# Layer 0's bias products off TensorE, zeros up to its gather, and another order of tiles and transfers in a four-layer graph kernel

## The edit

- `layer0_biases` goes. b1 of layer 0 is turned by one product into ten columns and added by VectorE with a relu behind it; b2 becomes a 26th row of `s20` against a row of ones in `maf`, so the spread product adds it.
- The zeros before the degrees are 5 in place of 7, those behind them 10 in place of 8, and they now stand right ahead of the gather; eps is spread behind it.
- `layer0_hidden` takes one group at a time, and the halves of tile 2 stand between its groups. `a1_split(3)` and `(4)` stand around `layer0_spread`, `a1_split(5)` behind tiles 6 and 7.
- Tile 1 is asked for ahead of layer 0's W1 weights, tile 2 ahead of its W2; the late nodes go by ScalarE's queue; W1 and b1 of layer 1 are asked for ahead of tiles 7 and 0.
- The rounded and low parts of layer 1's b1 are made by ScalarE and GpSimd in rows 0 and 32; the sum `xb` goes from VectorE to GpSimd. `split_lo(6)` and `(7)` move behind `x1` of steps 5 and 6 of the loop over blocks.

```diff
-LOWS = [3, 4, 5, 6, 7, 0, 1, 2]
+HIGHS = [1, 3, 4, 5, 2, 6, 7, 0]
+LOWS = [3, 4, 5, 0, 1, 2, 6, 7]
...
             nodes(EARLY, x_in)
+            tile(1)
             sp_.dma_start(w0[:, 0:G0 * E0], t_in["w10"]).then_inc(w10_in, 16)
-            tile(1)
-            nodes(LATE, x_late_in)
+            tile(2)
             sp_.dma_start(w0[:, G0 * E0:], t_in["w20"]).then_inc(w20_in, 16)
-            tile(2)
             nodes([0], x_first_in)
-            for j in (3, 4, 5, 6, 7, 0):
+            for j in (3, 4, 5, 6):
                 tile(j)
...
-            def layer0_biases():
-
-                pe.wait_ge(ones_ready, 1)
-                mm(hid[1][:, 0:G0 * C0 * N0], in0[0:G0 * C0, at_b1:at_b1 + P], in0[0:G0 * C0, at_sel:at_sel + G0 * C0 * N0],
-                   start=True, stop=False)
-                mm(acc2[0][0:N0, :], ones[0:1, 0:N0], in0[0:1, at_b2:at_b2 + HALF], start=True, stop=False)
-                mm(acc2[1][0:N0, 0:D], ones[0:1, 0:N0], in0[0:1, at_b2 + HALF:at_b2 + G0 * D], start=True, stop=False)
+            def layer0_bias():
+
+                pe.wait_ge(l0_b1_in, 16)
+                mm(mlp[:, D + 1:D + 1 + G0 * C0], b1rows[:, :], in0[0:G0 * C0, begin["eye"]:begin["eye"] + G0 * C0],
+                   start=True, stop=True).then_inc(l0_b1_mm, 1)
...
             pe.wait_ge(still_ready, 1)
-            keep_busy(turn, 7)
+            keep_busy(turn, 5)
+            layer0_degrees()
+            keep_busy(turn, 10)
+            layer0_gather()
+            layer0_bias()
             spread_eps()
-            layer0_degrees()
-            keep_busy(turn, 8)
-            layer0_biases()
-            layer0_gather()
-            a1_tile(1)
-            layer0_hidden()
+            a1_tile(1, 0)
+            a1_tile(1, 1)
+            layer0_hidden(0)
+            layer0_hidden(1)
+            a1_tile(2, 0)
+            for g in range(2, G0):
+                layer0_hidden(g)
+            a1_tile(2, 1)
             pe.wait_ge(eps_ready, 1)
             for k in EARLY:
                 eps_tile(k)
             layer0_support()
-            a1_tile(2)
+            a1_split(3)
+            layer0_spread()
+            a1_split(4)
             for k in LATE:
                 eps_tile(k)
-            layer0_spread()
-            for j in SPLIT:
-                a1_split(j)
-            a1_tile(6)
-            a1_tile(7)
+            for j in (6, 7):
+                a1_tile(j, 0)
+                a1_tile(j, 1)
+            a1_split(5)
             eps_tile(0)
...
             for k in LATE:
                 relu1(k)
-            for j in (1, 2):
-                split_hi(j)
...
+            act.wait_ge(w1_in, 48)
+            a(w1H[:, :], w1[:, :], ACT.Copy).then_inc(w1_hi, 1)
+            act.wait_ge(b1_clear, 1)
+            a(b1R[0:1, :], b1in[0:1, :], ACT.Copy).then_inc(b1_done, 1)
+            a(b1hi[LOROW:, :], b1in[LOROW:, :], ACT.Copy).then_inc(w1_hi, 1)
...
-            v.tensor_scalar(h10[:].rearrange("p i n -> p (i n)"), hid[1][:, 0:G0 * C0 * N0], 0.0, None, ALU.max
-                            ).then_inc(l0_h10, 1)
-            add_tile(0)
+            v.tensor_tensor(h10[:], hid[1][:, 0:G0 * C0 * N0].rearrange("p (i n) -> p i n", n=N0), along(b10, N0), ALU.add
+                            ).then_inc(l0_biased, 1)
+            dve.wait_ge(l0_biased, 1)
+            v.tensor_scalar(h10[:], h10[:], 0.0, None, ALU.max).then_inc(l0_h10, 1)
...
-            split_lo(6)
-            dve.wait_ge(w1_hi, 2)
-            v.tensor_tensor(w1L[:, :], w1[:, :], w1H[:, :].bitcast(F32), ALU.subtract)
-            v.tensor_scalar(b1lo[:, :], b1hi[:, :].bitcast(F32), b1sign[:, :], None, ALU.mult).then_inc(w_ready, 1)
-            split_lo(7)
-            dve.wait_ge(w_ready, 1)
-            dve.wait_ge(b1_clear, 1)
-            v.scalar_tensor_tensor(b1R[0:2, :], b1in[:, :], ident[0:2, 1:2], b1lo[:, :], ALU.mult, ALU.add).then_inc(w_ready, 1)
...
-            v.tensor_tensor(by_block(xb[:, :]), by_block(x[:, :]), over(b2bc, NB), ALU.add).then_inc(xb_done, 1)
...
                 if k < 2:
+                    split_lo(k + 1)
+                if k in (5, 6):
                     split_lo(k + 1)
...
+            pool.wait_ge(w1_hi, 2)
+            pool.wait_ge(ln1_pow, 3)
+            gp.tensor_tensor(b1R[LOROW:LOROW + 1, :], b1in[LOROW:, :], b1hi[LOROW:, :].bitcast(F32), ALU.subtract).then_inc(b1_done, 1)
+            pool.wait_ge(b1_done, 2)
+            pool.wait_ge(x_ready, 1)
+            pool.wait_ge(w_in, 32)
+            gp.tensor_tensor(by_block(xb[:, :]), by_block(x[:, :]), over(b2bc, NB), ALU.add).then_inc(xb_done, 1)
+            pool.wait_ge(xb_done, 1)
```

More of the change, by code:

```diff
@@ L28 @@
 ROWS0 = 32
+LOROW = 32
 LN_EPS, RMS_EPS = 1e-5, 1e-6
@@ L31 @@
           [3, 4, 5, 9, 10, 11]]
-FIELDS = {"x": D, "adj": N0, "eye": N0, "pairs": G0 * N0, "member": G0, "fusion": G0, "b2": G0 * D,
-          "select": G0 * C0 * N0, "b1": P}
+FIELDS = {"x": D, "adj": N0, "eye": N0, "pairs": G0 * N0, "member": G0, "fusion": G0, "b1": P, "b2": G0 * D,
+          "select": G0 * C0 * N0}
 ORDER = [*range(1, NB), 0]
@@ L98, in build @@
         b2bc, b3bc = (rows[:, HID + k * D:HID + (k + 1) * D] for k in range(2))
-        ident, epsI, eps, eps1 = sb("ident", [P, P]), sb("epsI", [P, P]), sb("eps", [P, 1]), sb("eps1", [1, 1])
-        b1in, b1hi, b1lo = sb("b1in", [2, HID]), sb("b1hi", [2, HID], F32R), sb("b1lo", [2, HID])
-        b1R, onesR, b1sign = sb("b1R", [P, HID], F32R), sb("onesR", [P, P], F32R), sb("b1sign", [2, 1])
+        ident, epsI, eps1 = sb("ident", [P, P]), sb("epsI", [P, P]), sb("eps1", [1, 1])
+        turned = sb("turned", [P, 1 + G0 * C0])
+        eps, b10 = turned[:, 0:1], turned[:, 1:]
+        b1in, b1hi = sb("b1in", [LOROW + 1, HID]), sb("b1hi", [LOROW + 1, HID], F32R)
+        b1R, onesR = sb("b1R", [P, HID], F32R), sb("onesR", [P, P], F32R)
         still = sb("still", [P, HALF], F32R)
@@ L114, in build @@
         nm3, ve3, rs3, rd3 = (sb(s, [P, NB]) for s in ("nm3", "ve3", "rs3", "rd3"))
-        in0 = sb("in0", [ROWS0, sum(FIELDS.values())])
-        at, field = 0, {}
+        at, begin = 0, {}
         for name, wide in FIELDS.items():
-            field[name] = in0[0:N0, at:at + wide]
+            begin[name] = at
             at += wide
+        in0, b1rows = sb("in0", [N0, begin["b1"]]), sb("b1rows", [G0 * C0, P])
+        field = {s: in0[:, begin[s]:begin[s] + wide] for s, wide in FIELDS.items() if begin[s] < begin["b1"]}
         x25, adj0, eye0, member, fus = (field[s] for s in ("x", "adj", "eye", "member", "fusion"))
@@ L125, in build @@
         a0 = sb("a0", [N0, N0])
-        ma, mas, maf, dd = (sb(s, [N0, G0, N0]) for s in ("ma", "mas", "maf", "dd"))
+        ma, mas, dd = (sb(s, [N0, G0, N0]) for s in ("ma", "mas", "dd"))
+        maf = sb("maf", [ROWS0, G0, N0])
         st0, mv0 = sb("st0", [N0, 6]), sb("mv0", [N0, 2])
@@ L132, in build @@
         gts, h10 = sb("gts", [P, G0, N0]), sb("h10", [P, G0 * C0, N0])
-        s20, o0 = sb("s20", [N0, G0, D]), sb("o0", [N0, G0 + 1, D])
+        s20, o0 = sb("s20", [ROWS0, G0, D]), sb("o0", [N0, G0 + 1, D])
         in0_in, x_in, w10_in, w20_in, small_in = (sem(s) for s in ("in0_in", "x_in", "w10_in", "w20_in", "small_in"))
@@ L146, in build @@
         ones_ready, w1_hi, still_ready = sem("ones_ready"), sem("w1_hi"), sem("still_ready")
-        b1_clear = sem("b1_clear")
+        b1_clear, b1_done = sem("b1_clear"), sem("b1_done")
+        b2_in, maf_ones, l0_biased = sem("b2_in"), sem("maf_ones"), sem("l0_h1_biased")
+        l0_b1_in, l0_b1_mm = sem("l0_b1_in"), sem("l0_b1_mm")
         const_ready, eps_ready, w_ready = sem("const_ready"), sem("eps_ready"), sem("weights_ready")
@@ L201, in nodes @@
                               t_in["x"][ks[0] * P:(ks[-1] + 1) * P, :].rearrange("(k p) d -> p k d", p=P)).then_inc(sem, 16)
-            sp_.dma_start(in0[:, :], t_in["in0"]).then_inc(in0_in, 16)
+            sp_.dma_start(in0[:, :], t_in["in0"][0:N0, 0:begin["b1"]]).then_inc(in0_in, 16)
             nodes(EARLY, x_in)
+            tile(1)
             sp_.dma_start(w0[:, 0:G0 * E0], t_in["w10"]).then_inc(w10_in, 16)
-            tile(1)
-            nodes(LATE, x_late_in)
+            tile(2)
             sp_.dma_start(w0[:, G0 * E0:], t_in["w20"]).then_inc(w20_in, 16)
-            tile(2)
             nodes([0], x_first_in)
-            for j in (3, 4, 5, 6, 7, 0):
+            for j in (3, 4, 5, 6):
                 tile(j)
             sp_.dma_start(w1[:, :], t_in["L1_gnn_W1"]).then_inc(w1_in, 16)
-            sp_.dma_start(b1in[:, :], t_in["L1_gnn_b1"].partition_broadcast(2)).then_inc(w1_in, 16)
+            for row in (0, LOROW):
+                sp_.dma_start(b1in[row:row + 1, :], t_in["L1_gnn_b1"].partition_broadcast(1)).then_inc(w1_in, 16)
+            for j in (7, 0):
+                tile(j)
             sp_.dma_start(rows[:, 0:HID + D], t_in["rows"][0:HID + D].partition_broadcast(P)).then_inc(w_in, 16)
@@ L238, in split_mm, with a1_tile @@
```

(135 more changed lines are left out.)

## The computation

```
h = relu(layernorm(x)); x[:25] += sum_g norm_w[g] * conv(conv(h_g, W1[g], b1[g]), W2[g], b2[g])   # 5 groups of the 25 nodes
      conv(x, W, b) = relu(D^-1/2 (A+I) D^-1/2 (x W) + b)       # A: the group's part of adj
h = relu(layernorm(x)); agg = eps*h + adj @ h                   # layer 1: adj is 1024x1024
      x += silu(rmsnorm(agg @ W1 + b1) * w) @ W2 + b2           # W1 128x512, W2 512x128
h = relu(layernorm(x)); x += softplus(xn Ws + (I - S_out adj S_in) xn Wn)    # layer 2
h = relu(layernorm(x)); x += relu(D adj D (h W^T + b))          # layer 3
```

## The kernel as it stood

| | before |
|---|---|
| time, median of 3 runs | 105.5 us (105.5 to 105.68) |
| profiled execution, own time | 105.76 us |
| span of its slowest core (core 6) | 103.9 us |
| spans of the eight cores | 100.6 to 103.9 us |
| busy TensorE / VectorE / ScalarE / GpSimd | 91.8 / 74.0 / 51.6 / 32.1 us |
| mean granted clock of the cores | 0.940 to 0.966 |
| one `split_lo` subtraction, mean | 1208 ns |

### Its profile

The page is one execution under the profiler, slowest core; times in us unless marked ns, Lnnn a source line. Parts: engine busy times, 40 slices in busy tenths (PEclk is TensorE's granted clock), DMA queues, the critical chain, the costliest instruction groups (busy, mean ns, idle before and its releaser), DMA issues.

```text
span 103.9 us, 1556 instructions; the slowest of 8 cores (100.6 to 103.9 us)
## 1 busy us (share of the span) xinstructions
PE 91.8 (88%) x473; PEld 70.4 (68%) x473; DVE 74.0 (71%) x255; ACT 51.6 (50%) x120; POOL 32.1 (31%) x54
## 2 busy tenths in 40 slices
PE   4999999999999987999399599999999889869950
PEld 3684569875885534679198298888889558748930
DVE  5472370717697989996999998888616969944491
ACT  3434006999000951660715857676556896570310
POOL 0052021000005000796662344422300389388000
PEclk9999955559999999999999999999999999999996
DMA  2999999999600000000000000000000000000033
GB/s 69 161 247 294 321 357 340 323 326 224 163 29 0 0 0 0 0 0 0 3 0 0 0 6 0 3 0 0 0 6 0 0 0 0 0 0 9 0 101 101
DMA packets 4384, 8.01 MB, mean 77 GB/s; under 512 B 373, under 2 KB 2678, under 8 KB 4376
## 3 DMA queue, kind: packets, MB, share of 16 engines
q1 hardware_dynamic: 4230, 7.84, 25.8%
q10 hardware_dynamic: 146, 0.07, 0.3%
HBM read 7.38 MB, written 0.52 MB: 76 GB/s over the span
## 4 chain that ended last, share of the span: by engine, by line
PE 57%; DVE 24%; issue 8%; ACT 5%; POOL 3%; DVEq 0%; ACTq 0%
PE turn L231 7%; PE acc L238 6%; PE acc L235 5%; PE acc L236 5%; PE mlp L354 5%; PE acc L245 4%; PE hid L293 4%; DVE rowsum L697 3%; PE turn L303 3%; DVE adjL L686 3%; POOL rs L1042 3%; PE acc L260 2%; DVE u L888 2%; PE acc L335 2%; PE turn L344 2%
## 5 line engine op out<-in xcount | busy, mean ns | idle before, releaser
L235 PE MATMUL acc<-adjH,v2H 128*128 128x512 f32 (+1 forms) x46 | 17.5, 380 | 2.2 <-ACT v2H L577 1.8
L238 PE MATMUL acc<-adjH,v2L 128*128 128x512 f32 (+1 forms) x46 | 16.7, 362 | 0.8 <-DVE v2L L875 0.8
L1042 POOL TENSOR_TENSOR rs<-ve,power 128x2 f32<-128x2 f32 (+3 forms) x7 | 6.5, 931 | 32.4 <-DVE ve L711 22.7
L236 PE MATMUL acc<-adjL,v2H 128*128 128x512 f32 (+1 forms) x46 | 16.2, 353 | 0.0
L532 ACT ACTIVATE h<-x,sh,rs 128x128 f32<-128x128 f32 x8 | 3.4, 483 | 17.2 <-DVE sh L718 17.2
L235 PEld LDWEIGHTS acc<-adjH,v2H 128*128 128x128 f32 x46 | 8.7, 189 | 4.1 <-ACT v2H L577 2.2
L231 PE MATMUL turn<-still 128*128 128x512 f32 x25 | 10.1, 562 | 1.5 <-DVE still L726 1.5
L238 PEld LDWEIGHTS acc<-adjH,v2L 128*128 128x128 f32 x46 | 8.6, 188 | 3.3 <-DVE v2L L875 1.2
L354 PE MATMUL mlp<-weights,sT 128*128 128x128 f32 x64 | 8.8, 281 | 1.7 <-DVE x L915 1.7
L354 PEld LDWEIGHTS mlp<-weights,sT 128*128 128x128 f32 x64 | 7.8, 191 | 3.5 <-issue 2.1
L245 PE MATMUL acc<-raw,h 128*128 128x512 f32 x20 | 10.0, 634 | 0.0
(11 more groups left out here) (187 smaller groups left out, 197.7 us busy)
## 6 DMA issues: line engine op xcount, KB each, us to landing
raw<-in_adjT SPq DMA_DIRECT2D x8, 512.0 KB, 12.6
w<-in_w SPq DMA_DIRECT2D x2, 640.0 KB, 9.7
out<-w SPq DMA_DIRECT2D x4, 128.0 KB, 1.8
weights<-in_weights SPq DMA_DIRECT2D x1, 448.0 KB, 16.5
rows<-in_rows SPq DMA_DIRECT2D x1, 320.0 KB, 13.7
x<-in_x SPq DMA_DIRECT2D x1, 256.0 KB, 10.8
w<-in_L_gnn_W SPq DMA_DIRECT2D x1, 256.0 KB
x<-in_x SPq DMA_DIRECT2D x1, 192.0 KB, 3.5
```

The lines of the kernel that those rows point to most:

```text
L235: mm(dst, sH, mH, start=start, stop=False)
L236: mm(dst, sH, mL, start=False, stop=False)
L238: return mm(dst, sL, mH, start=False, stop=stop)
L1042: return gp.tensor_tensor(dst, src, power[0:dst.shape[0], 0:n], ALU.pow)
```

## Forecast, written ahead of the run

TensorE was taken to bound the kernel up to layer 1's hidden products. From 105.5 us, 7.7 came off for three terms and 2 were added, giving 99.8, set to 99.5 for core 0's slow start; range 96.8 to 102.3.

## Measured

Run time went up by 3.6%.

| | before | after |
|---|---|---|
| time, median | 105.59 us (105.5 to 105.88, 4 runs) | 111.17 us (108.87 to 112.63, 4 runs) |
| profiled execution, own time | 105.76 us | 110.07 us |
| span of its slowest core | 103.9 us (core 6) | 108.3 us (core 4) |
| spans of its other cores | 100.6 to 103.8 us | 99.6 to 107.3 us |
| busy TensorE / VectorE / ScalarE / GpSimd | 91.8 / 74.0 / 51.6 / 32.1 us | 94.2 / 75.0 / 52.8 / 36.2 us |

The ratio is 1.0362 [1.0326, 1.0398]: slower by 3.6%. (It leaves disturbed runs out and the median does not.)

What follows compares the result with a forecast made beforehand.

Steps and rivals of the forecast that it cites:

- Bias products off TensorE, about 2 us: Right before the gather: layer 0's bias products, 0.93 and 1.03 us, shrink with the third to one product of ten columns.
- no wait for `b1R`, 1.1 us: At layer 1's hidden products: TensorE's 1.12 us wait goes, as ScalarE and GpSimd build `b1R` early.
- upper clock in front, 4.5 to 5 us: About 13 to 23 us on core 6: avoiding half clock saves 3.4 us on W1 and first W2 products, 4.5 to 5 overall.
- Zeros up to the gather and dense halves between the W1 products should keep much of this.: Layer 0 on TensorE: zeros before the gather and dense halves among W1 products keep much of the 4.5 to 5 us.
- Tile 1 comes earlier, so I expect TensorE to find its tiles landed.: Front of the kernel: with tile 1 arriving earlier, TensorE was expected to find its tiles landed; no separate size given.
- 0.5 us more on average: A half-clock stretch may still come in front or around the one-column row sums; 0.5 us, as the slowest core counts.
- 1.5 us given back: Cost of VectorE's added relu step, GpSimd's `xb` ahead of the first mean square, and two `split_lo` in the block loop.
- The strongest way to slower: Clock falls in front and at row sums, only bias products saved, `split_lo` and `xb` give back 2.4 + 1.2 us: near 106.5 us.
- Core 0 before as the model of a core without a fall: Layer 0: core 0's W1 and first W2 products, 2.52 and 1.93 us, against core 6's 4.30 and 3.60 at half clock.

## Looking back

### Why the prediction was wrong

The forecast was 99.5 us (96.8 to 102.3), faster with chance 0.94; measured were 111.17 us, slower by 3.6% [3.3%, 4.0%]. The main cause: on one or two cores of each run TensorE's clock fell to half in front, right after the zeros had brought it up, as the engine then ran thin products and stood idle for late small transfers. In the profiled run the hidden products of layer 1 started at 38.7 and 38.9 us on two such cores, on the others at 31.5 to 33.5. With eight products with zeros put in that wait, and nothing else changed, the kernel took 104.3 us. The second cause: behind that point every core lost about 4 us (68.1 to 69.6 us for 64.2 to 65.0), most of it in two waits for VectorE. The six other cores had gained enough in front to pay for that; the one or two that fell had not, and they set the time.

- **Bias products off TensorE, about 2 us; no wait for `b1R`, 1.1 us; upper clock in front, 4.5 to 5 us.** The sum came true where the clock held: the start of layer 1's hidden products moved from 39.64 to 31.52 us on core 6, 8.1 us for the 7 to 8 forecast. How it divides over the three terms was not measured, and a wait for epsilon of 1.24 us is in it.
- **"Zeros up to the gather and dense halves between the W1 products should keep much of this."** This is the step that failed. The zeros did bring the clock up before the gather, but behind them came gather, turn of b1 and spread of epsilon, a few thin products, and idle time of 0.7 to 2.2 us on seven of eight cores. On core 4 the clock was at 0.50 from 13.3 to 20.9 us, both dense halves of tile 2 inside it: once the clock is down, they run at half speed too (2.06 us for 1.10). That core's front was 0.9 us shorter than that of the slowest core before. The Trainium skill, page "TensorE: Matmul & The Clock Gate", section "HAM oscillation — how this bites in real kernels", describes a kernel whose waits for transfers bring the clock down so that the next products start cold. Cores 1 and 4 here show the same behind waits of 2.22 and 1.04 us, shorter than the 3 to 5 us of that kernel.
- **"Tile 1 comes earlier, so I expect TensorE to find its tiles landed."** The tiles mostly had landed. Not looked at was the move of the spread of epsilon from ahead of the degrees to behind the gather, while its 4 bytes went from second to fifth in ScalarE's queue, behind 256 KB of nodes. They were asked for at 2.66 us and TensorE could go on at 10.1 us. Asking for them first did not help, at 109.51 us: the engine then waited up to 2.1 us for b1 or 1.5 us for a tile, and six of eight cores fell.
- **"0.5 us more on average" for a stretch at half clock, as the slowest core counts.** Mis-sized by far for a fall in front. It put the start of the hidden products 5 to 7 us behind the other cores, and the time is that of the worst of eight cores, so the average over cores says little. Before, the loss in front was nearly common to all and hid this: on seven of eight cores the hidden products started at 38.3 to 39.6 us, four of them after a fall, and the other three because their clock came up late (their four products of tile 1, from 13.66 us on, still took 3.7 to 3.8 us, for 1.98 at the upper clock). A fall at the row sums was cheap: before, the four cores that had one took 64.8 to 65.0 us behind the start of the hidden products, the four without it 64.2 to 64.3.
- **1.5 us given back.** Measured: 3.8 us on core 6 behind the start of the hidden products. 2.6 us of it lie ahead of the row sums, and they have two parts. GpSimd's `xb` held VectorE: two row additions took 4.53 us for 2.47, and TensorE waited 1.27 us for `aggL`. And the fourth row addition had gone from a place where VectorE otherwise waited 1.02 us for ScalarE to behind it, so the wait ahead of the row sums grew from 0.26 to 1.69 us, and all eight cores fell there. `xb` was priced by its place in GpSimd's queue, not by what it does to VectorE; the row addition was not priced at all. With `xb` back on VectorE the stretch up to the row sums went from 9.9 to 8.3 us, and with the row addition back too to 7.0, on all eight cores. With both undone, and the zeros in the wait, the kernel took 100.82 us, 4.4% under the kernel before.
- **The strongest way to slower** named the falls in front and at the row sums together, and `xb`, and put them at 106.5 us. That was the right way with too small a chance and price: against the slowest core before, the slowest core had a front 0.9 us shorter, not the 2 us of the bias products, with a wait of 1.04 us for epsilon in it; and its part behind was 5.3 us longer, not 3.6, as the longer wait ahead of the row sums was left out.
- **Core 0 before as the model of a core without a fall** was sound for the products' durations. But the thin bias products were not the sole cause of the falls of before: put ahead of the zeros in the kernel before, they left six of eight cores falling, and the time at 105.25 us.

What stays open: why one core falls and its neighbour with the same wait does not. Core 3 idled 1.92 us for epsilon and kept its clock; core 4 idled 1.04 us and lost it. The traces show one difference: on the two cores that fell the clock came up last. Their zeros ahead of the gather took 3.61 and 3.66 us, those of the six others 2.3 to 2.9. Over the four profiled kernels that had such a wait (the kernel after, with epsilon first, with `xb` on VectorE, and with the row addition moved too) twelve cores fell right behind a wait of 0.93 us or more. Eleven of them had zeros of 3.58 to 4.42 us and one of 2.90, while the nine cores that kept their clock through such a wait had zeros of 2.65 to 3.44 us. So a clock that came up late and then a wait go together with the fall; no run changed the one without the other, so this is a reading of traces and not shown by an experiment. The Trainium skill, page "TensorE: Matmul & The Clock Gate", section "What's actually happening", says that the product at which the clock comes up differs from run to run of one kernel. The traces agree, and show it from core to core.

Of the 1.2 us that core 6 lost behind the row sums, about 0.6 follow the first of the two `split_lo` that moved into the block loop, as TensorE waits 0.50 us there for ScalarE behind it. Moving them back was not tried, and the rest was not traced to a cause.

### What to carry to other kernels

When work is taken out of a full engine's queue, ask which transfer or engine ends the next wait, above all for tiny transfers behind large ones in the same queue; that wait may cost the clock as well as its own length. On several cores, forecast the worst core by listing which falls can now meet on it, and try zeros in a short wait between thin products, about as long as the wait. A sum that is moved to GpSimd is priced by what VectorE does at that time.

### What the runs showed of the hardware

- Work added to a wait can make a kernel faster: eight products (2.11 us at the upper clock) took the time from 111.17 to 104.3 us.
- Behind an idle time of 1.04 us between thin products core 4 had a stretch at half clock of over 10 us; on core 3 of the same run 1.92 us did no harm. The clock had come up later on core 4 (zeros of 3.66 us, for 2.66). The granted clock thus differs between cores that run the same program.
- VectorE's addition of two tensors in SBUF and GpSimd's addition exclude each other: 4.53 us for 2.47 beside one GpSimd instruction, 1.78 us for 0.69 beside another that works on a single row. The Trainium skill, page "SBUF — State Buffer", section "Who interferes with whom", says that a VectorE instruction with two SBUF inputs contends with a GpSimd one that reads SBUF, that the port pair they share is an exclusive lock, and that the order of issue decides who blocks. The traces agree: `w1L`, which started 0.04 us behind `b1R` (1.27 us), took 1.78 us, and 0.69 us before the change, with nothing on GpSimd beside it; of the two additions beside `xb` the one that started behind it took 3.29 us, for 1.22.
- 4 bytes, fifth in a queue behind 256 KB, released TensorE 7.5 us after they were asked for.
